# A graph-attention layer on one core: the destinations' places move from VectorE to GpSimd, between its gathers

## What was changed

VectorE's four steps are gone. GpSimd does them, as five steps (the last one is split into a multiplication and an addition), in the turn of the chunk itself: three after its first 11 gathers, two after the rest. Each step waits for the one before. GpSimd's waits for VectorE's progress give way to one wait for ScalarE's copy of the sums of the chunk that had the buffer five chunks ago, so it may run up to five chunks ahead. VectorE waits at the start of each chunk until the places of that chunk are there.

```diff
...
-TURN = T // 5
-AHEAD = 2
+FIRST_TURN = 11
...
+        place_step = sem("place_step")
...
             pool.wait_ge(table_out, 16)
             pool.wait_ge(node_rows_out, 16)
-            def gather_chunk(i, u, first):
-                c = i * U + u - AHEAD
-                phases = ((picked, count(c * PICKS + 2)), (picked, count(c * PICKS + 4)), (picked, count(c * PICKS + 7)),
-                          (msg_added, count(c + 1)), (sums_ready, count(c + 1)))
+            def gather(u, tiles):
+                for t in tiles:
+                    nc.gpsimd.indirect_dma_start(
+                        gath[u][:, t, :], None, table_dram,
+                        bass.IndirectOffsetOnAxis(ap=meta_sb[u][:, t:t + 1], axis=0)).then_inc(gathered[u], 16)
+            def chunk(i, u, first):
+                c = i * U + u
+                dst_first = dstc[u][:, 1:T + 1].rearrange("p (a b) -> p a b", b=BLOCK)[:, :, 0]
                 pool.wait_ge(meta_in[u], (i + 1) * 16)
                 pool.sem_inc(gather_turns, 1)
-                for k, (phase, reached) in enumerate(phases):
-                    if not first:
-                        pool.wait_ge(phase, reached)
-                        pool.sem_inc(gather_turns, 1)
-                    for t in range(k * TURN, min((k + 1) * TURN, T - TS[u])):
-                        nc.gpsimd.indirect_dma_start(
-                            gath[u][:, t, :], None, table_dram,
-                            bass.IndirectOffsetOnAxis(ap=meta_sb[u][:, t:t + 1], axis=0)).then_inc(gathered[u], 16)
+                if not first:
+                    pool.wait_ge(rows_sums, count(c - U + 1))
+                    pool.sem_inc(gather_turns, 1)
+                gather(u, range(0, FIRST_TURN))
+                nc.gpsimd.tensor_copy(dstc[u][:], meta_sb[u][:, T:2 * T + 1]).then_inc(place_step, 1)
+                pool.wait_ge(place_step, c * 4 + 1)
+                pool.sem_inc(gather_turns, 1)
+                nc.gpsimd.tensor_scalar(hic[u][:], dst_first, 1.0 / NPP, 0.5 / NPP - 0.5, ALU.mult,
+                                        ALU.add).then_inc(place_step, 1)
+                pool.wait_ge(place_step, c * 4 + 2)
+                pool.sem_inc(gather_turns, 1)
+                nc.gpsimd.tensor_scalar(hic[u][:], hic[u][:], ROUND, ROUND, ALU.add, ALU.subtract).then_inc(
+                    place_step, 1)
+                gather(u, range(FIRST_TURN, T - TS[u]))
+                pool.wait_ge(place_step, c * 4 + 3)
+                pool.sem_inc(gather_turns, 1)
+                nc.gpsimd.tensor_scalar(loc[u][:], hic[u][:], -float(NPP), None, ALU.mult).then_inc(place_step, 1)
+                pool.wait_ge(place_step, c * 4 + 4)
+                pool.sem_inc(gather_turns, 1)
+                nc.gpsimd.tensor_tensor(loc[u][:], loc[u][:], dst_first, ALU.add).then_inc(places_ready, 1)
             for u in range(U):
-                gather_chunk(0, u, u < AHEAD)
+                chunk(0, u, True)
             with pool.Fori(1, ITERS) as i:
                 for u in range(U):
-                    gather_chunk(i, u, False)
+                    chunk(i, u, False)
             for u in range(U):
                 pool.wait_ge(stored[u], 16 * ITERS + 1)
...
                     dve.wait_ge(own_steps, at + taken[0])
                 return stage_done
-            def dst_first(u):
-                return dstc[u][:, 1:T + 1].rearrange("p (a b) -> p a b", b=BLOCK)[:, :, 0]
-            placed = [0]
-            def place(n, i, u, at=0):
-                if n == 0:
-                    dve.wait_ge(meta_in[u], (i + 1) * 16)
-                    placed[0] = step(v.tensor_copy(dstc[u][:], meta_sb[u][:, T:2 * T + 1]))
-                    return
-                need(placed[0], at)
-                if n == 1:
-                    placed[0] = step(v.tensor_scalar(hic[u][:], dst_first(u), 1.0 / NPP, 0.5 / NPP - 0.5,
-                                                     ALU.mult, ALU.add))
-                elif n == 2:
-                    placed[0] = step(v.tensor_scalar(hic[u][:], hic[u][:], ROUND, ROUND, ALU.add, ALU.subtract))
-                else:
-                    v.scalar_tensor_tensor(loc[u][:], hic[u][:], -float(NPP), dst_first(u), ALU.mult,
-                                           ALU.add).then_inc(places_ready, 1)
             v.memset(keep[:, :, 0:1], 0.0)
             v.memset(sums[:], 0.0).then_inc(zeros_ready, 1)
             v.memset(sign_sums[:], 0.0)
...
             v.tensor_tensor(s_dst[:, 0, :], s_dst[:, 0, :], out_of[:], ALU.add).then_inc(s_parts, 1)
-            for n in range(4):
-                place(n, 0, 0)
             v.tensor_scalar(half128[:], free128[:], 0.5, None, ALU.add)
             done(v.tensor_scalar(wtail[:], free128[:], part[:, 0:1], None, ALU.subtract))
             v.tensor_scalar(mtail[:], wtail[:], 1.0, None, ALU.is_equal)
...
             def chunk(i, u, at, final):
                 c = i * U + u
                 after = (i if u < U - 1 else i + 1, (u + 1) % U)
+                dve.wait_ge(places_ready, c + 1)
                 k_pen = step(v.tensor_tensor(pen[:], dstc[u][:, 1:T + 1], dstc[u][:, 0:T], ALU.is_equal))
                 picks(c, 0)
                 need(k_pen, at)
...
                 k = step(v.scalar_tensor_tensor(alpha[:], alpha[:], SLOPE, alpha[:], ALU.mult, ALU.max))
                 need(k, at)
                 k = step(v.tensor_tensor_scan(mrun[:, 1:T + 1], pen[:], alpha[:], mrun[:, 0:1], ALU.add, ALU.max))
-                if not final:
-                    place(0, *after, at)
                 need(k, at)
                 k = step(v.tensor_tensor(args[:, 1, :], mrun[:, 0:T], pen[:], ALU.add))
                 v.tensor_tensor(args[:, 0, :], alpha[:], mrun[:, 1:T + 1], ALU.subtract)
                 need(k, at)
                 v.tensor_tensor(args[:, 1, :], args[:, 1, :], mrun[:, 1:T + 1], ALU.subtract).then_inc(
                     args_ready, 1)
-                if not final:
-                    place(1, *after, at)
                 dve.wait_ge(sums_ready, count(c))
                 v.tensor_copy(terms[:, :, 0:1], sums[:, :, T:T + 1])
-                if not final:
-                    place(2, *after, at)
-                if not final:
-                    place(3, *after, at)
                 dve.wait_ge(exp_done, c + 1)
                 v.tensor_copy(terms[:, F_IN, 1:T + 1], wts[:, 0, :])
                 k = step(v.tensor_tensor(terms[:, 0:F_IN, 1:T + 1].rearrange("p f t -> p t f"), msg[:, :, 0:F_IN],
...
                 take(0, 0, j)
             select_first(0, 1)
             before = steps[0]
-            STEPS = U * 11
+            STEPS = U * 8
             with dve.Fori(0, ITERS - 1) as i:
                 for u in range(U):
                     chunk(i, u, i * STEPS, False)
```

## The program it belongs to

```
h     = relu(layernorm(x))
xl    = h @ hetero_w[node_type] + hetero_b[node_type]        # a row of 32 per node
alpha = lrelu([xl[dst], xl[src], lrelu(emb[edge_type]), lrelu(edge_attr @ edge_attr_w)] @ att_w)
alpha = softmax of alpha over the edges of one dst
msg   = [xl[src], lrelu(edge_attr @ edge_attr_w)] @ lin_w * alpha
out   = x + segment_sum(msg, dst)
```

## The kernel as it stood

| what | value |
|---|---|
| time before, median of 3 runs | 4142.84 us (4139.95 to 4142.91) |
| profiled execution: its time, its span | 4139.31 us, 4137.4 us |
| busy: TensorE | 3213.4 us (78%) |
| busy: GpSimd | 3142.1 us (76%) |
| busy: VectorE | 2290.2 us (55%) |
| busy: ScalarE | 876.9 us (21%) |
| mean granted TensorE clock | 0.893 |
| chain that ended last | GpSimd 59%, issue 19%, TensorE 14%, VectorE 4%, DMA 3% |

### One profiled run, no edit

How to read it: one execution, slowest core, us unless ns; L and a number is a source line. 1 busy time by engine, 2 the same in 40 slices (tenths; PEclk the granted TensorE clock), 3 DMA queues, 4 the chain that set the end, 5 groups by cost and what they waited for, 6 DMA issues and landing times.

```text
span 4137.4 us, 66290 instructions
## 1 busy us (share of the span) xinstructions
PE 3213.4 (78%) x22013; PEld 1850.1 (45%) x22013; DVE 2290.2 (55%) x6107; ACT 876.9 (21%) x2080; POOL 3142.1 (76%) x2793
## 2 busy tenths in 40 slices
PE   4499887888888888888888887887888878878810
PEld 3255444444444444454444454444444544545410
DVE  5666555555555555554554555555545555555535
ACT  2032222222222221221221221222222222222100
POOL 0677777777777777777777777777777777777757
PEclk9699999999998998998998998999998988999955
DMA  5332322223222232232232222322322322223122
GB/s 170 108 91 63 72 60 71 64 60 75 60 65 70 60 72 62 60 75 59 61 74 59 68 67 59 75 60 59 75 60 60 75 60 66 68 60 74 27 58 72
DMA packets 189055, 284.79 MB, mean 69 GB/s; under 512 B 75379, under 2 KB 144092, under 8 KB 187934
## 3 DMA queue, kind: packets, MB, share of 16 engines
q1 hardware_dynamic: 74046, 159.72, 13.1%
q0 software_dynamic: 90368, 55.56, 11.4%
q10 hardware_dynamic: 24288, 64.79, 4.3%
HBM read 207.16 MB, written 72.67 MB: 68 GB/s over the span
## 4 chain that ended last, share of the span: by engine, by line
POOL 59%; issue 19%; PE 14%; DVE 4%; DMA 3%; POOLq 1%; SPq 0%; ACT 0%; DVEq 0%; ACTq 0%
POOL gath L500 56%; PE ps_misc L705 9%; PE ps_pick L717 2%; DMA gath<-table_dram,meta 2%; POOL hib L540 1%; PE ps_misc L701 1%; DVE dst_f L1057 1%; PE ps_misc L670 1%; DVE dscore L1085 0%; DVE gath L1076 0%; POOL hi_f L540 0%; POOL dst_f L540 0%; DVE node_buf L1131 0%; POOL node_buf L540 0%; PE ps_msg L749 0%
## 5 line engine op out<-in xcount | busy, mean ns | idle before, releaser
L500 POOL DMA_INDIRECT gath<-table_dram,meta x2675 | 3031.2, 1133 | 926.3 <-issue 801.5
L705 PE MATMUL ps_misc<-parts,dst_f 128*128 128x462 bf16 x9450 | 2110.4, 382 | 0.0
L705 PEld LDWEIGHTS ps_misc<-parts,dst_f 128*128 128x128 bf16 x9450 | 931.8, 102 | 1084.0 <-issue 340.6
L1085 DVE TENSOR_REDUCE dscore<-ps_pick 128x4 f32<-128x512 f32 x875 | 537.0, 630 | 338.0 <-PE ps_pick L717 326.3
L1131 DVE TENSOR_TENSOR node_buf<-gath,ps_msg 128x495 f32<-128x495 f32 x125 | 83.8, 670 | 1153.0 <-DMA gath<-table_dram,meta 1153.0
L717 PE MATMUL ps_pick<-s_dst,onehot 122*128 122x128 bf16 x9375 | 615.8, 220 | 84.0 <-issue 68.6
L717 PEld LDWEIGHTS ps_pick<-s_dst,onehot 122*128 122x128 bf16 x9375 | 556.2, 98 | 157.6 <-issue 84.1
L600 ACT ACTIVATE wts<-args 128x50 f32<-128x50 f32 x125 | 30.7, 246 | 2537.8 <-DVE args L1152 2537.8
L761 PE MATMUL ps_msg<-hi_f 128*128 128x98 bf16 x625 | 57.0, 233 | 436.0 <-DVE node_buf L1133 436.0
L1057 DVE TENSOR_SCALAR dst_f<-dst_f,part_group 128x128 bf16<-128x128 f16 x1750 | 360.5, 285 | 0.7 <-DMA h<-sel_lo_dram 0.7
L1076 DVE TENSOR_REDUCE gath<-ps_misc 128x33 f32<-128x462 f32 x450 | 282.6, 628 | 134.3 <-PE ps_misc L705 134.3
(11 more groups left out here) (238 smaller groups left out, 1451.5 us busy)
## 6 DMA issues: line engine op xcount, KB each, us to landing
hib<-digit_dram SPq DMA_DIRECT2D x125, 612.5 KB
rows_dram<-rows ACTq DMA_DIRECT2D x125, 437.5 KB, 6.0
gath<-table_dram,meta POOLq DMA_INDIRECT x2675
attr<-edge_attr_t_in SPq DMA_DIRECT2D x125, 200.0 KB
dst_f<-sel_code_dram SPq DMA_DIRECT2D x125, 128.0 KB
hib<-digit_dram SPq DMA_DIRECT2D x250, 50.0 KB
rows_dram<-gath ACTq DMA_DIRECT2D x1, 8575.0 KB, 48.8
hib<-digit_dram SPq DMA_DIRECT2D x250, 25.0 KB
```

The lines of the kernel that those rows point to most:

```text
L500: nc.gpsimd.indirect_dma_start(gath[u][:, t, :], None, table_dram, bass.IndirectOffsetOnAxis(ap=meta_sb[u][:, t:t + 1], axis=0)).then_inc( ...
L705: last = nc.tensor.matmul(ps_sel[:, j % 2, 0:VW * GN], sel_onehot[:, g, j * P:(j + 1) * P], parts[:, k, g, :], start=False, stop=(g == NG ...
L1085: v.tensor_reduce(dscore[:, tiles], ps_pick[:, g % 2, 0:n * LO].rearrange("p (t m) -> p t m", m=LO), AX.X, ALU.max).then_inc(picked, 1)
```

## Measured

Slower: a run takes 7.6% more time than it did.

The changed kernel took 4455.8 us in the median of 8 runs (4444.9 to 4464.41), the kernel before 4140.29 us in 8 runs beside them: a ratio of 1.076, with a 95% interval of 1.0748 to 1.0772. It is slower by 315 us.

A forecast was written before the change was run, and what follows sets the result against it. The prediction took GpSimd's row of gathers to bound the kernel. To 4143 us it added 270 for the steps, took off 28 for waits and added 10 at the end: about 4395 us, range 4280 to 4510.

The forecast's parts named there:

- What bounds the loop: In the loop, GpSimd's 2675 gathers of 1133 ns with about 0.30 us before each: some 3.83 ms of 4.14 ms.
- The price of the steps: Five place steps added on GpSimd in each chunk: 2.1 to 2.2 us a chunk, times 125, some 270 us.
- the three waits for an own step: On GpSimd in each chunk, three exposed waits for its own preceding step, estimated at 0.3 us each.
- the turning between gathers and steps: On GpSimd in each chunk, turning twice from gathers to arithmetic, estimated at some 0.4 us.
- The waits that go: GpSimd's waits on VectorE in the loop, which the change removes: up to 28 us saved.
- The end: After the last gather, VectorE work that stood ahead of its 14.27 us wait falls behind: about 10 us added.
- The other side: Steps slip into the 0.30 us between gathers at no cost, only waits go: about 4120 us; chance of faster 0.06.

## Review

### Why the prediction was right

**The cause.** The changed kernel is slower, 4455.8 us against 4140.29 us, because GpSimd issues gathers through the whole loop with 0.30 us between them, waiting for no other engine, and the five place steps were put into that row at 2.6 us a chunk, 326.9 us in all. With the steps on GpSimd written to tiles that nobody reads, and VectorE working as before, the kernel was slower by the same factor (1.0756, the change itself 1.076); with the new waits alone and no steps it was slightly faster (0.9958).

**What bounds the loop.** The prediction said that GpSimd does, by 2675 gathers of 1133 ns with 0.30 us before each, and that VectorE's four steps were off the path since VectorE stood waiting 1153 us for gathered rows. This held. Taking the steps off VectorE bought nothing visible: the run in which VectorE kept them was slower by the same factor as the change, and in the changed kernel its waiting time only moved to the start of the chunk, 1278.9 us.

**The price of the steps, foreseen as 2.1 to 2.2 us a chunk or 270 us.** This is the term that was too small. Measured between the run with the new waits alone and the run with the steps added, it is 326.9 us or 2.6 us a chunk. By part, a chunk: the five steps 1.33 us instead of 0.85 (166.6 us over 125 chunks; they took 0.20 to 0.39 us each in the mean, where 0.17 was estimated from set-up operations of 128, 158 and 284 ns, the first two of which only write; the 284 ns were called the largest, though one onto 128 x 128 took 322 ns); the three waits for an own step 0.60 instead of 0.9 (75.0 us with small gaps); the turning between gathers and steps 0.47 as against 0.4 (58.3 us); and 0.24 us of longer gathers that the sum didn't have (29.4 us; their cause stays open). In the changed kernel itself the steps are dearer, 271.5 us, and the gathers cheaper, by 102.4 us against the run with the steps added: VectorE's scan of the running sums stretched some GpSimd instruction in 124 of 125 chunks, there 55 rounding steps, 14 casts and 55 gathers, in the kernel before 124 gathers. The prediction had no such stretch; that the dearer steps and the cheaper gathers nearly cancel is luck for its sum. Moving the three steps behind five more gathers, out of the scan's way, gave back about 36 us (ratio 1.0672), and no more.

**The waits that go, foreseen as up to 28 us.** They were worth 14.4 us (4125.08 to 4110.7 us with the new waits alone). Only one wait, of 14.6 us, was a true one. The other 44 were 0.30 us each, the same gap that stands before every gather, and came back as "issue".

**The end, foreseen as 10 us.** From the end of the last gather to the end of the program it was 176.4 us before (3961.0 to 4137.4) and is 184 us after (4268.5 to 4452.5).

**The sum.** 4143 + 270 - 28 + 10 gave 4395 us. With the measured terms it is 4140 + 327 - 14 + 8, or 4461 us, beside 4455.8 us. The two mis-sized terms erred the same way, by 57 and 14 us, and the point came out 61 us low; the range of 4280 to 4510 us held it, with the mechanism as forecast.

**The other side.** It was said that the steps might slip into the 0.30 us between gathers. They don't: in the changed kernel the gap stands again before the next gather in mid-chunk (0.17 to 0.38 us), and before the one behind the chunk's last step it is 0.70 us in the median instead of 0.30, with the steps and their waits in full beside it.

### What to carry to other kernels

Before work is moved to an engine that seems 24% free, look at whether its idle time is waiting or the gap that goes with each of its own instructions: here 801.5 of its 995 idle us were such gaps before gathers, and the added steps weren't absorbed by them. A tiny operation costs here what its start, its wait and its turn cost (five of them 2.6 us with the longer gathers; in the median the cast of 26 elements per partition took 0.22 us, the addition of 5 took 0.20), so count instructions and waits, not elements. And a short wait in the table of waits is worth only what it exceeds the usual gap by: 28.0 us listed were 14.4 us gained.

### What the runs showed of the hardware

In the changed kernel one of GpSimd's smallest operations stretched sevenfold: the rounding of 128 x 5 elements took 264 ns at least and 1989 ns at most, and in the stretch shown (2017.9 to 2019.9 us) its span matches that of VectorE's scan within 0.1 us. The kernels show the coincidence, and that it goes away when the step is put elsewhere (293 ns in the mean); they don't show which of the scan's accesses holds the step up.

The gathers stretch too, and that is the larger sum. In the kernel before (ns: shortest, median, longest):

```profile
L500 POOL DMA_INDIRECT gath<-table_dram,meta x2675: 941/947/3910, 99.7 to 3960.1; - x192
```

Against a mean of 1133 ns this makes about 500 us of the span (2675 times 0.186 us). Of the 2675 gathers 511 took over 1.1 us. The VectorE operation that overlaps them most is the scan for 124, the product of messages and weights for 123, and a comparison that writes a bf16 tile for 246. The price of 1133 ns is thus not a fixed price of a gather. No run here removes such an overlap, so what that would give is open.

TensorE's granted clock was 0.893 in the mean before and 0.845 after; it was 0.894 with the new waits alone and 0.864 with the steps added on GpSimd for nobody to read. In the changed kernel TensorE's work of a chunk comes in one lump with a pause behind it. Four stretches of a table by window in the kernel after, three of them shown (window, length, busy time and count of each engine, granted clock, share and GB/s of the DMA):

```profile
1988.50:2000.50 12.00, 0.23 (x2) 0.00 (x0) 0.78 (x3) 0.78 (x3) 8.66 (x12) 0.60 0.43 108
2000.50:2003.40 2.90, 2.84 (x25) 2.82 (x26) 2.90 (x12) 2.12 (x8) 2.60 (x2) 0.50 0.05 6
...
2021.70:2023.40 1.70, 1.70 (x27) 1.50 (x25) 0.64 (x1) 0.00 (x0) 1.39 (x2) 1.00 1.01 302
```

TensorE was busy 0.23 of the 12 us up to 2000.5; in the 2.9 us behind, the granted clock was 0.50, the lower of the two levels (1.2 of 2.4 GHz), and 24 picks took 2.74 us. At 2021.7, behind steady work, it was 1.00 and 24 picks took 1.50 us. In the loop it cost nothing that the waits show: behind the first gather, which waits 98.0 us for the table, all idle time before gathers is "issue".
